# Low parts of the later weight pieces made by GpSimd instead of VectorE

### Which function is being tuned?

```python
x = x + layernorm(attn(layernorm(x), wq, bq, wk, bk, wv, bv, wo, bo))
xt = layernorm(x)                                   # 4096 rows of 256
topk_w, topk_idx = top_k(xt @ Ws + bs, 2)           # 2 of 8 experts
g = einsum('td,edf->tef', xt, Wg)                   # Wg, Wu: 8 x 256 x 688, float32
u = einsum('td,edf->tef', xt, Wu)
y = einsum('tef,efd->ted', silu(g) * u, Wd)         # Wd: 8 x 688 x 256, float32
x = x + layernorm(weighted sum of the chosen y)
```

### Which lines change?

GpSimd makes the low parts of pieces 12 to 23, those of groups 4 to 12, 16 and 17. It first scales the stage in place, in an operation of its own, behind its second cut of the group (its first in the second group of a batch), once ScalarE's high part is made; it makes the low part behind its next cut. VectorE keeps only the four in the first batch. VectorE's clearing of some rows behind the last piece moves from step 7 to step 11 of group 17.

```diff
-        POOLED = tuple(range(EARLY)) + tuple(PIECES_AT[0, g][0] for g in range(G))
+        POOLED = (tuple(range(EARLY)) + tuple(PIECES_AT[0, g][0] for g in range(G))
+                  + tuple(range(EARLY + sum(PIECES_OF[:G]), PIECES)))
...
+                def scale_here(n):
+                    pool.wait_ge(hi_ready, n + 1)
+                    gp.tensor_scalar(stage_of(n), stage_of(n), WSCALE, None, ALU.mult).then_inc(scaled_ready, 1)
+
                 def low_part(n):
...
                             if first and c == 0:
                                 low_part(PIECES_AT[b, g][0])
+                            if not first and at in ((0, 1), (1, 0), (2, 1), (3, 1)):
+                                for piece in PIECES_AT[b, g]:
+                                    scale_here(piece)
+                            if not first and at in ((0, 2), (1, 1), (2, 2), (3, 2)):
+                                for piece in PIECES_AT[b, g]:
+                                    low_part(piece)
...
-                                for m in PIECES_AT[b, g][1:] if first else PIECES_AT[b, g]:
+                                for m in PIECES_AT[b, g][1:] if first else ():
                                     low_half(m, i - (10 if first else LOW_AT[g][0]))
...
-                            if (grp, i) == (LAST_PIECES, 7):
+                            if (grp, i) == (LAST_PIECES, 11):
```

### What does the profiler show before the change?

One profiled execution on the slowest core, in us unless ns is written; L12 is line 12 of the kernel. 1 busy time (PEld: TensorE's weight loads), 2 busy tenths in 40 slices (PEclk: granted clock), 3 DMA queues, 4 the chain that ended last, 5 costly groups with the idle time before them and its releaser, 6 DMA issues.

```text
span 864.7 us, 21755 instructions
## 1 busy us (share of the span) xinstructions
PE 711.5 (82%) x6822; PEld 472.5 (55%) x6822; DVE 626.7 (72%) x2042; ACT 547.6 (63%) x1117; POOL 408.2 (47%) x475
## 2 busy tenths in 40 slices
PE   3677777768787889799989998988979999999930
PEld 1254444444453355455555555557857888888820
DVE  6877898888787888998889889565744445445438
ACT  4688775857666567677667776664635555555527
POOL 2643332443334335655556566656563343343327
PEclk9979998988896599999989999999999999999975
DMA  6434332445350111221112121212346233333248
GB/s 198 140 102 144 98 100 61 136 140 163 122 184 13 59 45 27 44 37 33 27 33 49 26 34 32 57 22 55 57 99 142 42 45 47 45 44 46 38 109 304
DMA packets 74009, 69.10 MB, mean 80 GB/s; under 512 B 6832, under 2 KB 67888, under 8 KB 73904
## 3 DMA queue, kind: packets, MB, share of 16 engines
q1 hardware_dynamic: 60624, 53.23, 20.4%
q0 software_dynamic: 13280, 14.49, 11.9%
HBM read 34.04 MB, written 31.29 MB: 76 GB/s over the span
## 4 chain that ended last, share of the span: by engine, by line
PE 38%; DVE 14%; issue 8%; POOL 7%; ACT 4%; DMA 1%; DVEq 0%; SPq 0%; ACTq 0%; POOLq 0%
PE bank L1895 13%; PE bank L1917 10%; PE bank L1739 5%; PE bank L1757 3%; DVE unused L1168 2%; POOL expert_rows L784 2%; PE bank L1646 2%; POOL pT L758 2%; ACT gu_part L1085 1%; PE bank L1677 1%; DVE stage L1344 1%; DVE stage L1352 1%; POOL stage L774 1%; DVE stats L1116 1%; POOL std L700 1%
## 5 line engine op out<-in xcount | busy, mean ns | idle before, releaser
L984 ACT ACTIVATE pT<-bank 128x512 f16<-128x512 f32 (+1 forms) x384 | 200.0, 534 | 101.4 <-PE bank L1646 99.4
L758 POOL TENSOR_SCALAR_AFFINE_SELECT pT<-pT 128x512 f16<-128x512 f16 x128 | 91.6, 782 | 146.4 <-ACT pT L984 146.2
L1155 DVE TENSOR_REDUCE nmax<-bank 128x1 f16<-128x384 f32 (+2 forms) x216 | 125.9, 599 | 29.1 <-PE bank L1635 27.5
L1895 PE MATMUL bank<-tile_xT,gu_part 128*128 128x256 f16 (+1 forms) x1100 | 134.2, 278 | 6.7 <-DVE stage L1455 4.7
L1895 PEld LDWEIGHTS bank<-tile_xT,gu_part 128*128 (+1 forms) x1100 | 107.9, 101 | 30.0 <-issue 8.8
L1455 DVE SCALAR_TENSOR_TENSOR stage<-bank,stage 128x512 f32<-128x512 f32 (+1 forms) x100 | 55.5, 555 | 79.6 <-ACT stage L1037 63.0
L1168 DVE CUSTOM_DVE_ANT_0 unused<-bank,mask 128x384 f16<-128x384 f32 (+2 forms) x224 | 103.0, 484 | 8.2 <-PE bank L1624 7.3
L784 POOL DMA_INDIRECT expert_rows<-tile_y,tile_dest x52 | 83.6, 1607 | 53.0 <-ACT tile_y L969 43.7
L1917 PE MATMUL bank<-wd_part,stage 128*128 (+2 forms) x850 | 103.4, 274 | 2.9 <-ACT stage L1046 2.2
L1739 PE MATMUL bank<-tile_xT,gu_part 128*128 128x256 f16 (+1 forms) x616 | 86.5, 279 | 15.3 <-DVE stage L1352 15.2
L1917 PEld LDWEIGHTS bank<-wd_part,stage 128*128 128x128 f16 (+2 forms) x850 | 77.1, 98 | 23.0 <-issue 14.0
(11 more groups left out here) (201 smaller groups left out, 1424.7 us busy)
## 6 DMA issues: line engine op xcount, KB each, us to landing
expert_rows<-tile_in SPq DMA_DIRECT2D x8, 1024.0 KB, 7.4
stage<-wg SPq DMA_DIRECT2D x8, 688.0 KB
stage<-wu SPq DMA_DIRECT2D x8, 688.0 KB
stage<-wd SPq DMA_DIRECT2D x8, 640.0 KB
tile_in<-dispatch_rows SPq DMA_DIRECT2D x39, 130.0 KB
gu_part<-expert_rows SPq DMA_DIRECT2D x16, 256.0 KB, 6.2
out<-gu_part SPq DMA_DIRECT2D x16, 256.0 KB, 2.6
x_sb<-x SPq DMA_DIRECT2D x8, 256.0 KB
```

The source lines that it names most:

```text
L758: last = gp.affine_select(out=diagonal, in_=diagonal, compare_op=ALU.is_ge, fill=0.0, base=0, pattern=[[0, J], [1, P]], channel_multiplier=-1)
L984: sc.activation(pT[:, lo:hi], ST_BANK[i % 2][:, 0:hi - lo], ACT.Exp, scale=1.0 / INV_SCALE).then_inc(p_ready, 1)
L1155: v.tensor_reduce(columns, S_BANK[i % 2][:, 0:n * len(heads)].rearrange("p (j n) -> p j n", n=n), AX.X, ALU.max, negate=True).then_inc(s_m ...
L1895: last = mm(target, keep["gu"][part][:, bass.ds(col + (kd * GU + at), width_)], tile_xT[(WOVEN + m) % 2][:, kd, :], start=(s == 0), stop=( ...
```

### How long did it take before?

| what | before |
| --- | --- |
| time, median of 3 runs | 868.1 us (867.2 to 880.59) |
| profiled execution, its own time | 866.49 us |
| span of the profiled execution | 864.7 us |
| busy: PE, DVE | 711.5 us (82%), 626.7 us (72%) |
| busy: ACT, POOL | 547.6 us (63%), 408.2 us (47%) |
| DVE in 40 slices, tenths | 6877898888787888998889889565744445445438 |
| POOL in 40 slices, tenths | 2643332443334335655556566656563343343327 |
| POOL cut, L758, 128x512 f16 | x128, mean 782 ns |

### What happened to the run time?

Run time went up by 3.6%.

| | before | after |
| --- | --- | --- |
| time, median | 868.9 us | 898.9 us |
| ratio to before, 95% interval | | 1.0358 [1.0325, 1.0391] |
| profiled execution, its own time | 866.49 us | 894.48 us |

The kernel is 3.6% slower: about 30 us, where 11 us less was forecast (857 for 868.1). The page after: its span, the busy times, and three rows of the 40 slices (22.3 us each now).

A forecast was written before the change was run, and what follows sets the result against it. The prediction took the loop behind the first batch as the bound: TensorE fills a score bank, VectorE, the busiest engine, takes its maxima before refilling. 868.1 - 14 (relief of VectorE) + 3 (late last load) = 857 us, between 846 and 869.

The forecast's parts named there:

- VectorE's work on the weights: Behind the first batch: twelve pieces taken off VectorE, about 31 us, of which some 20 us were on the chain of waits.
- 14 of the 20 us: Time expected back: 70% of VectorE's 20 us on the path, as issue, score matmuls and other VectorE work share the chain.
- GpSimd's 61 us: Twelve low parts and scalings at 5.1 us each, said to fit mostly into the 75.2 us its cuts wait for ScalarE.
- A scaling is 2.1 us: Estimate for GpSimd scaling 1376 elements, untimed there, from 782 ns for a cut of 512 elements.
- The last piece's load: Freed by GpSimd about 3 us later, with ScalarE already waiting 2.3 us for it: 3 us lost.
- The way to the other side: Mutual slowing, cuts 2 us late twice in twelve groups: 48 us waits against 20 us gain, 896 us; over 2% slower 0.07.

### Why was the prediction wrong?

The main cause of the 30 us: while GpSimd scales a staged piece (3.7 to 4.1 us) or makes its low part (2.9 to 3.1 us), a VectorE addition, multiplication or scaling that starts inside it, with all its operands in SBUF, ends only with it or in its last 0.7 us, however small it is. A scaling of 4 numbers took 3.22 us so. These instructions stand in one queue with the maxima for which TensorE waits. Over the changed stretch VectorE's arithmetic took 53.5 us beyond the shortest times of the same operations on the same shapes, 6.0 us before; with GpSimd's work on the twelve pieces cut to eight columns it was 7.5 us, and the kernel took 846.3 us for 898.9.

The steps of the prediction, one by one:

- *VectorE's work on the weights, some 31 us, is on the path for 20 us.* Right as to the path. With VectorE relieved and GpSimd's work left out but for eight columns, the kernel was 21 us faster (ratio 0.9748; 16 to 27 us by its interval). Only 14 of the 20 us were counted as coming back; here all came. The work itself was 28.2 us: the sum took the longest large half of a piece (1.24 us) and the shortest small one (0.19 us) for all, and on average they took 0.93 and 0.36 us.
- *GpSimd's 61 us fit into its waits, so they cost nothing but the last load.* This is the step that failed. They fitted as far as the cuts go, which were no later (TensorE's waits for them 5.9 us, before 8.2). But GpSimd's waits are not free when its operations hold another engine. With the streaming work all but left out and GpSimd kept busy 62 us at the same places by square roots of 12 or 16 numbers in a partition, the kernel took 859.2 us; with the 82 us of streaming operations, 898.9. VectorE's arithmetic took 7.4 and 53.5 us beyond its shortest times in the two. The roots left the queue no earlier: TensorE's matmuls waited 7.6 us for cuts beside them and 5.7 us in the changed kernel, ScalarE 10.0 and 7.3 us for the last piece's load. The idle row of one engine says nothing of what its work does to its neighbours.
- *A scaling is 2.1 us, from the cut's rate.* Mis-sized: 3.70 us for 1376 numbers, 4.08 for 1536, so 82 us of added work and not 61. Leaving the scaling out but for eight columns gave 867.0 us, level with before.
- *The last piece's load is late and costs 3 us.* Right in kind, too small: ScalarE waited 7.3 us for it, before 2.3, and with the last three pieces back on VectorE the kernel took 888.3 us, 10.6 less. That difference holds the stretches of VectorE that these pieces caused, too.
- *The way to the other side: GpSimd's operations and VectorE slow each other, cuts come late, 896 us.* The time was nearly met, but by luck: its 48 us stood for late cuts (and counted twelve groups where the pieces stand in eleven), and the cuts were not late. Only the first half of the way came: VectorE was slowed, GpSimd was not (its low part kept 2.6 us). It should have had more than 7 chances in 100, since the trace of the kernel before shows the hold, where GpSimd makes a low part in the first batch:

```profile
43.92 3.10 POOL L745 TENSOR_TENSOR wd_part<-stage,wd_part 128x1536 f16<-128x1536 f32 x1 [4.25 <-ACT stage L917]
44.31 3.38 DVE L1136 TENSOR_SCALAR xn<-x_sb,mean,rstd 128x256 f16<-128x256 f16 x2
```

Two VectorE scalings, 342 ns each on average later in the same run, took 3.38 us here; the first of them started inside the low part and ended 0.08 us behind it. Twelve pieces with two such operations each would have bounded the holds at the 61 us that were given to GpSimd.

The measured times split the loss: VectorE's relief took off some 21 us, a GpSimd queue as busy as with the roots put on 13 us (859.2 - 846.3), and the streaming operations in their place 40 us more (898.9 - 859.2). That is a split of the same times and no check of them. The 40 us hold also what the 20 us cost by which the roots were shorter; that was not separated. Nor was the clock: from group 4 to group 18 TensorE was granted 1.2 GHz for 72 us before, 116 us after, 51 us with eight columns and 75 us with the roots. What part of the differences runs over the lower clock stays open. Group 8 (counted from 0) is 5.7 us longer at a clock as high as before (0.83 for 0.81), so the holds cost time without it.

The rule that the page "SBUF — State Buffer" of the Trainium skill gives in the section "Who interferes with whom" is that VectorE and GpSimd share one pair of SBUF ports under an exclusive lock: VectorE needs it for two SBUF inputs or in a two-port mode (one in which it works through the shared pair besides its own), and the second to come is blocked. The trace agrees: 3.22 us for 4 numbers, ending with the scaling, while maxima out of PSUM kept their 684 ns. The page has the lock held for the whole instruction and counts any reading of SBUF by GpSimd. Here 45 of 45 such instructions of VectorE ran undisturbed inside roots that read SBUF, too, and some that were held ended up to 0.7 us ahead of GpSimd's operation; the measurement decides.

### What carries over to other kernels?

Before work goes to an idle engine, ask what it shares with the busy one: here a GpSimd operation that streams staged weights stops VectorE's additions, multiplications and scalings on SBUF for the rest of its length, and a tiny instruction ahead of a critical one then delays that by microseconds (3.22 us for one of 4 numbers). Look in a trace for short instructions that end together with a long one of the other engine; the sum of time beyond the shortest of each form measures how long they were held. Cutting each long operation into eight freed the neighbour (that sum fell from 53.5 to 16.8 us) but made GpSimd's work 115 us for 82; TensorE then waited 21.1 us for cuts and ScalarE 15.1 us for the last load, and the kernel stood at 889.6 us: cut only where that queue has room.

### What did the runs show of the hardware that was not expected?

- On GpSimd a scaling of float32 in place with one input (3.70 us for 1376 numbers, 2.7 ns each) is slower per number than a subtraction with two inputs and a float16 output (2.61 us for 1280, 2.0 ns each). The page "GPSIMD Engine Reference" of the Trainium skill, section "Engine selection", has GpSimd about twice as slow as VectorE for two-input operations and one-input work roughly at line rate; these two operations, of different output types, do not agree, as the one with one input is the slower.
- Sixteen roots in a partition take 2.90 us on GpSimd, 12 take 2.29, and VectorE works on undisturbed beside them (45 of 45 of its SBUF additions, multiplications and scalings that start inside one end inside it).
- An eighth of the scaling takes 645 ns where an eighth of the whole would be 462, and an eighth of a low part 485 for 327 (2.61 us / 8).
- A hold can pass from one GpSimd operation to the next: a VectorE operation on 8 numbers, 0.17 us at its shortest, started inside a cut at 307.91 us and took 6.29 us, until the second of two low parts behind the cut ended.
- VectorE's row statistics read SBUF and were not held (0.73 us for two inside a scaling).
